# A new start-up for a Mamba-2, MLP and LoRA block: norm scales, weight split and first convolution groups

**Trace summary.** One profiled execution on the slowest core, in us unless ns is written; L12 is line 12 of the kernel. 1 busy time (PEld: TensorE's weight loads), 2 busy tenths in 40 slices (PEclk: granted clock), 3 DMA queues, 4 the chain that ended last, 5 costly groups with the idle time before them and its releaser, 6 DMA issues.

```text
span 893.0 us, 10502 instructions
## 1 busy us (share of the span) xinstructions
PE 813.0 (91%) x3618; PEld 651.1 (73%) x3618; DVE 503.3 (56%) x832; ACT 348.3 (39%) x554; POOL 404.5 (45%) x492
## 2 busy tenths in 40 slices
PE   1784999979989899999999999999999999999945
PEld 0563877758768688787788888888888888888834
DVE  5564875785599545434457555537555537333274
ACT  4255547455535656323432323333333323233200
POOL 6125534462443654233436544347544448344233
PEclk9996999989999999999999999999999999999968
DMA  7101000201202241291341434232433242300101
GB/s 272 48 0 47 24 25 25 71 24 48 72 25 95 106 141 36 101 336 48 119 153 42 171 118 142 83 133 83 160 117 111 83 165 102 112 12 12 56 15 48
DMA packets 35029, 79.89 MB, mean 89 GB/s; under 512 B 4257, under 2 KB 4257, under 8 KB 34977
## 3 DMA queue, kind: packets, MB, share of 16 engines
q1 hardware_dynamic: 34976, 79.21, 25.5%
HBM read 70.81 MB, written 8.39 MB: 89 GB/s over the span
## 4 chain that ended last, share of the span: by engine, by line
PE 65%; DVE 4%; POOL 1%; issue 1%; ACT 1%; POOLq 0%; ACTq 0%; DVEq 0%
PE p_in L585 35%; PE p_d L604 4%; PE p_s L604 4%; PE p_st L604 4%; PE p_y L604 4%; PE p_o L563 4%; PE p_o L537 2%; PE p_in L449 2%; PE p_y L499 1%; DVE bn L1392 1%; PE p_o L646 1%; PE p_tr L553 1%; PE p_tr L545 1%; DVE front L1397 1%; PE p_y L526 0%
## 5 line engine op out<-in xcount | busy, mean ns | idle before, releaser
L585 PE MATMUL p_in<-turned_hi,wide 128*128 128x512 f32 x896 | 294.3, 399 | 0.0
L1101 POOL TENSOR_TENSOR wide<-front,wide 128x512 fp32r<-128x512 f32 x112 | 159.7, 1446 | 211.4 <-ACT wide L824 211.4
L585 PEld LDWEIGHTS p_in<-turned_hi,wide 128*128 128x128 f32 x896 | 168.9, 189 | 39.7 <-issue 0.5
L585 PE MATMUL p_in<-turned_lo,wide 128*128 128x512 f32 x448 | 177.0, 395 | 0.0
L1379 DVE TENSOR_TENSOR p_in<-p_in,g 128x512 f32<-128x512 f32 x56 | 39.0, 697 | 140.9 <-PE p_in L585 140.9
L449 PE MATMUL p_in<-turned_hi,wide 128*128 128x512 f32 x320 | 110.5, 411 | 8.3 <-DVE front L1247 7.5
L585 PEld LDWEIGHTS p_in<-turned_lo,wide 128*128 128x128 f32 x448 | 84.6, 189 | 19.3 <-issue 0.5
L449 PEld LDWEIGHTS p_in<-turned_hi,wide 128*128 128x128 f32 x320 | 62.8, 196 | 26.5 <-DVE front L1247 10.7
L840 ACT CAST wide<-p_in 128x512 fp32r<-128x512 f32 x45 | 26.4, 587 | 137.2 <-DVE p_in L1379 130.0
L835 ACT ACTIVATE g<-p_in 128x512 f32<-128x512 f32 x56 | 33.5, 599 | 113.9 <-PE p_in L585 113.8
L449 PE MATMUL p_in<-turned_lo,wide 128*128 128x512 f32 x160 | 65.0, 406 | 0.0
(11 more groups left out here) (249 smaller groups left out, 1589.3 us busy)
## 6 DMA issues: line engine op xcount, KB each, us to landing
front<-gate_up SPq DMA_DIRECT2D x56, 512.0 KB, 4.0
zs<-down SPq DMA_DIRECT2D x28, 256.0 KB, 4.6
xin<-down SPq DMA_DIRECT2D x28, 256.0 KB, 5.4
xin<-x SPq DMA_DIRECT2D x8, 512.0 KB, 4.0
xr<-x SPq DMA_DIRECT2D x16, 256.0 KB, 2.7
h_scratch<-xr SPq DMA_DIRECT2D x16, 256.0 KB, 2.0
front<-h_scratch SPq DMA_DIRECT2D x4, 1024.0 KB, 5.7
xr<-x SPq DMA_DIRECT2D x8, 512.0 KB, 4.5
```

The source lines that it names most:

```text
L585: ins = nc.tensor.matmul(out[:, :], l[:, k, which, :], zts(r, j, k * BT, BT), start=(c == 0), stop=(c == 3 * KD - 1))
L1101: ins = nc.gpsimd.tensor_tensor(gu_lo[n % RING][:, part], gu_raw[n % GU_RAW][:, part], gu_hi[n % RING][:, part].bitcast(F32), ALU.subtract)
```

**Old kernel.**

| what | before |
|---|---|
| median of 3 runs | 897.57 us (894.21 to 901.44) |
| the profiled execution, its own time | 894.85 us |
| its span | 893.0 us |
| PE, PE weight loads busy | 813.0 us (91%), 651.1 us (73%) |
| DVE, ACT, POOL busy | 503.3 us (56%), 348.3 us (39%), 404.5 us (45%) |
| PE busy in the first 75.6 us | 38.10 us |
| PE busy from 120 to 175 us | 53.67 of 55 us |
| one convolution tap on VectorE (48 of them) | 750 ns |
| three taps of a group, in one stretch of the first block | 46.58 to 48.91 us |
| one projection group of 12 matmuls, at full pace | about 2.8 us (61.2 to 64.4 us holds the last one) |

**Reference program.**

```python
x = x + _layernorm(_L0_attn_ref(_layernorm(x), ...))   # RMS norm, Mamba-2, residual, RMS norm, gated MLP, residual
x = x + _layernorm(_L0_ffn_ref(_layernorm(x), ...))    # 512x512 linear with 8 LoRA adapters

h = rmsnorm(hidden_states, ln1_w)
zxbcdt = h @ w_in.T                                    # 512 -> 1284
z, xs, Bs, Cs, dt = split(zxbcdt)                      # 512, 128, 128, 512, 4
xBC = silu(conv1d_causal(concat(xs, Bs, Cs), conv_w) + conv_b)   # 4 taps
dt = softplus(dt + dt_bias)
# chunked scan over 128-row chunks (cumulative decay, scores, state), then gating by silu(z) and w_out
```

**Change tried.** The first block's norm scales are computed in another way. The chain of twelve small operations on GpSimd (two of them powers) becomes two powers on GpSimd and four small operations on VectorE; the second power is taken of a closed form of the variance and no longer of the first one's result. This holds for all blocks. The input weights are no longer scaled in place by VectorE and then split: ScalarE (first two slices) and GpSimd (last two) write the scaled high half straight from the raw weights, and VectorE makes the low half with one scale-and-subtract. The first block's four transposes go to four banks, and its six convolution groups to six banks. The statistics and the scales of the second block move ahead of the first block's taps, and ScalarE normalises the second block between the evacuations of the first; in later blocks GpSimd takes the powers ahead of the low half of the weighted x instead of behind it. The clearing of the state goes from VectorE to GpSimd, and the low half of the output weights is made in four pieces. The core of the diff:

```diff
-        turn_banks = [p_in[0], p_in[1], p_in[0], p_in[1]]
+        first_conv = [p_in[0], p_st, p_o, p_tr, p_d, p_s]
         dt_ps = p_in[1][:, 0:TILES * 2 * HEADS].rearrange("p (u e) -> p u e", u=TILES)
 
-        def bank(g):
+        def bank(j, g):
+            if j == 0 and 1 <= g <= CONV:
+                return first_conv[g - 1]
             return p_in[(g + 1) % 2]
+
+        def turn_bank(j, u):
+            return (p_tr, p_d, p_s, p_y)[u] if j == 0 else p_in[u % 2]
...
                 if g == 0:
                     t.wait_ge(s["zt_lo_made"].sem, s["zt_lo_made"].at(j))
+                elif j == 0 and g <= CONV:
+                    pass
+                elif j == 0 and g < 3 + CONV:
+                    t.wait_ge(s["tap"].sem, s["tap"].at(0, TAPS - 1))
+                    t.wait_ge(s["dt_abs"].sem, s["dt_abs"].at(0))
...
+                        if (j, g) == (0, 1):
+                            t.wait_ge(wi_lo_made.sem, wi_lo_made.at(0, k + 1))
...
+            t.wait_ge(consts.sem, consts.at(0, 4))
             for u in range(TILES):
                 turn(0, u)
-            t.wait_ge(wi_lo_made.sem, wi_lo_made.at(0, KD))
-            t.wait_ge(wi_lo_pool.sem, wi_lo_pool.at(0, 2))
+            t.wait_ge(wi_hi_pool.sem, wi_hi_pool.at(0, 2))
+            t.wait_ge(wi_hi_made.sem, wi_hi_made.at(0, 2))
+            t.wait_ge(wdt_made.sem, wdt_made.at(0, 1))
             project(0, 0)
             project(0, 1)
...
             def split_w(k):
-                a.wait_ge(win_scaled.sem, win_scaled.at(0, k + 1))
-                nc.scalar.copy(wi_hi[:, k, :], wv[:, k, 0:NW])
-                nc.scalar.copy(wdt[:, k, 0:HEADS], wv[:, k, NW:D_PROJ]).then_inc(wi_hi_made.sem, 1)
-
-            for k in range(KD):
-                split_w(k)
+                a.wait_ge(win_in[k].sem, win_in[k].at(0, 16))
+                a.wait_ge(ln1_in.sem, ln1_in.at(0, 16))
+                nc.scalar.activation(wi_hi[:, k, :], wv[:, k, 0:NW], ACT.Identity, scale=ln1_sb[:, k:k + 1])
+                nc.scalar.activation(wdt[:, k, 0:HEADS], wv[:, k, NW:D_PROJ], ACT.Identity, scale=ln1_sb[:, k:k + 1])\
+                    .then_inc(wi_hi_made.sem, 1)
+
+            split_w(0)
+            split_w(1)
             for u in range(TILES):
...
-            for g in range(2, 2 + CONV - 1):
-                evacuate(0, g)
+            evacuate(0, 2)
             a.wait_ge(wout_in.sem, wout_in.at(0, 16))
             nc.scalar.copy(wo_flat[0], zs[:, ZS:ZS + HEADS * D_MODEL]).then_inc(wo_hi_made.sem, 1)
-            for g in range(1 + CONV, NG):
+            evacuate(0, 3)
+            for u in range(HALF):
+                normalise(1, u)
+            evacuate(0, 4)
+            for u in range(HALF, TILES):
+                normalise(1, u)
+            for g in range(5, 3 + CONV):
                 evacuate(0, g)
             silu(0, 0, 5)
             silu(0, 5, 1)
             split_b(0, 0)
             split_c(0, 0)
+            evacuate(0, 9)
             split_state(0, 0)
-            for u in range(TILES):
-                normalise(1, u)
+            evacuate(0, 10)
...
+            nc.gpsimd.memset(state[:, :, :, :], 0.0).then_inc(zeroed.sem, 1)
...
+            def powers(j):
+                outs = [lz[:, 0, :]] + ([lnk[:, 2 * j * TILES:(2 * j + 1) * TILES]] if j < BLOCKS else [])
+                for n, out in enumerate(outs):
+                    g.wait_ge(s["ln_ready"].sem, s["ln_ready"].at(j, n + 1))
+                    if n == 0:
+                        g.wait_ge(s["normed"].sem, s["normed"].at(j - 1))
+                    nc.gpsimd.tensor_tensor(out, lt[:, n, :], mhalf[:, :], ALU.pow).then_inc(s["ln_pow"].sem, 1)
...
+                if q == 1 and i + 2 <= BLOCKS:
+                    powers(i + 2)
                 if keeps_state(i, q):
                     low_xs(i, q)
-                if q == 1 and i + 2 <= BLOCKS:
-                    norm_scales(i + 2)
...
             g.wait_ge(consts.sem, consts.at(0, 5))
-            norm_scales(0)
-            wv = cx[:, 0:KD * D_PROJ].rearrange("p (k n) -> p k n", k=KD)
-            for k in range(1, KD, 2):
-                g.wait_ge(wi_hi_made.sem, wi_hi_made.at(0, k + 1))
-                nc.gpsimd.tensor_tensor(wi_lo[:, k, :], wv[:, k, 0:NW], wi_hi[:, k, :].bitcast(F32), ALU.subtract)\
-                    .then_inc(wi_lo_pool.sem, 1)
+            powers(0)
+            g.wait_ge(ln1_in.sem, ln1_in.at(0, 16))
+            for k in (2, 3):
+                g.wait_ge(win_in[k].sem, win_in[k].at(0, 16))
+                nc.gpsimd.tensor_scalar(wi_hi[:, k, :], wv[:, k, 0:NW], ln1_sb[:, k:k + 1], 1.0, ALU.mult, ALU.mult)
+                nc.gpsimd.tensor_scalar(wdt[:, k, 0:HEADS], wv[:, k, NW:D_PROJ], ln1_sb[:, k:k + 1], 1.0, ALU.mult, ALU.mult)\
+                    .then_inc(wi_hi_pool.sem, 1)
+            powers(1)
             spread(0, 0)
             mask(0, 0)
             g.wait_ge(wo_hi_made.sem, wo_hi_made.at(0, 1))
-            nc.gpsimd.tensor_tensor(wo_flat[1], zs[:, ZS:ZS + HEADS * D_MODEL], wo_flat[0].bitcast(F32), ALU.subtract)\
-                .then_inc(wo_lo_made.sem, 1)
+            for h in range(HEADS):
+                ins = nc.gpsimd.tensor_tensor(wo_lo[:, h, :], zs[:, ZS + h * D:ZS + (h + 1) * D], wo_hi[:, h, :].bitcast(F32),
+                                              ALU.subtract)
+            ins.then_inc(wo_lo_made.sem, 1)
             low_b(0, 0)
             low_c(0, 0)
-            norm_scales(1)
...
+            def prepare_scales(j):
+                mean, var = mv[:, :, 0], mv[:, :, 1]
+                v.wait_ge(s["mean_var"].sem, s["mean_var"].at(j))
+                if j == BLOCKS:
+                    nc.vector.tensor_tensor(lt[:, 1, :], mean, mean, ALU.mult).then_inc(s["ln_step"].sem, 1)
+                    v.wait_ge(s["ln_step"].sem, 1)
+                    nc.vector.scalar_tensor_tensor(out=lt[:, 0, :], in0=lt[:, 1, :], scalar=EPS, in1=var, op0=ALU.add,
+                                                   op1=ALU.add).then_inc(s["ln_ready"].sem, 1)
+                else:
+                    nc.vector.tensor_scalar(lt[:, 0, :], var, 1.0 + EPS, EPS * EPS, ALU.mult, ALU.add)\
+                        .then_inc(s["ln_ready"].sem, 1)
+                    nc.vector.tensor_scalar(lt[:, 1, :], var, EPS, None, ALU.add).then_inc(s["ln_ready"].sem, 1)
+
+            def finish_scales(j):
+                mean = mv[:, :, 0]
+                rstd, m2 = (lnk[:, (2 * j + n) * TILES:(2 * j + n + 1) * TILES] for n in range(2))
+                for n, (scale, shift) in enumerate(((lz[:, 0, :], lz[:, 1, :]), (rstd, m2))):
+                    v.wait_ge(s["ln_pow"].sem, s["ln_pow"].at(j, n + 1))
+                    nc.vector.scalar_tensor_tensor(out=shift, in0=mean, scalar=-1.0, in1=scale, op0=ALU.mult, op1=ALU.mult)\
+                        .then_inc(s["ln_scale"].sem, 1)
...
+                if q == 1 and i + 2 < BLOCKS:
+                    finish_scales(i + 2)
...
-            nc.vector.memset(state[:, :, :, :], 0.0).then_inc(zeroed.sem, 1)
             stats(0)
-
+            prepare_scales(0)
+            finish_scales(0)
             v.wait_ge(ln1_in.sem, ln1_in.at(0, 16))
             wv = cx[:, 0:KD * D_PROJ].rearrange("p (k n) -> p k n", k=KD)
 
-            def scale_w(k):
-                v.wait_ge(win_in[k].sem, win_in[k].at(0, 16))
-                nc.vector.tensor_scalar(wv[:, k, :], wv[:, k, :], ln1_sb[:, k:k + 1], None, ALU.mult)\
-                    .then_inc(win_scaled.sem, 1)
-
             def low_w(k):
-                v.wait_ge(wi_hi_made.sem, wi_hi_made.at(0, k + 1))
-                if k % 2 == 0:
-                    nc.vector.tensor_tensor(wi_lo[:, k, :], wv[:, k, 0:NW], wi_hi[:, k, :].bitcast(F32), ALU.subtract)
-                nc.vector.tensor_tensor(wdt[:, k, HEADS:], wv[:, k, NW:D_PROJ], wdt[:, k, 0:HEADS].bitcast(F32), ALU.subtract)\
+                if k < 2:
+                    v.wait_ge(wi_hi_made.sem, wi_hi_made.at(0, k + 1))
+                else:
+                    v.wait_ge(wi_hi_pool.sem, wi_hi_pool.at(0, k - 1))
+                nc.vector.scalar_tensor_tensor(out=wi_lo[:, k, :], in0=wv[:, k, 0:NW], scalar=ln1_sb[:, k:k + 1],
+                                               in1=wi_hi[:, k, :].bitcast(F32), op0=ALU.mult, op1=ALU.subtract)\
                     .then_inc(wi_lo_made.sem, 1)
 
-            scale_w(0)
-            scale_w(1)
+            def low_wdt():
+                v.wait_ge(wi_hi_pool.sem, wi_hi_pool.at(0, 2))
+                for k in range(KD):
+                    ins = nc.vector.scalar_tensor_tensor(out=wdt[:, k, HEADS:], in0=wv[:, k, NW:D_PROJ],
+                                                         scalar=ln1_sb[:, k:k + 1], in1=wdt[:, k, 0:HEADS].bitcast(F32),
+                                                         op0=ALU.mult, op1=ALU.subtract)
+                ins.then_inc(wdt_made.sem, 1)
+
             low_w(0)
-            scale_w(2)
-            scale_w(3)
             low_w(1)
```

(78 more changed lines are left out.)

5 lines of the change are left out of this document (2 added, 3 removed).

**After the run.** Change in run time: -3.3%.

| | before | after |
|---|---|---|
| median | 895.89 us (892.03 to 901.44, 4 runs) | 864.36 us (863.01 to 865.85, 4 runs) |
| ratio | 1 | 0.9666, 95% interval 0.9633 to 0.9698 |
| span of the profiled execution | 893.0 us | 861.3 us |
| PE busy, whole span | 813.0 us (91%) | 806.2 us (94%) |
| PE busy, first 50 us | 24.63 us | 35.33 us |

The kernel is 31.5 us faster: the way that was forecast, but by more than the range of 868 to 884 us allowed. One run of the kernel before that was made beside the experiments, 947.8 us at a mean granted clock of 0.837, was in a slower state and is left out of all figures here.

What follows compares the result with a forecast made beforehand. The prediction took an unoverlapped chain over all engines to bound the start, and PE the rest. Saving 21.6 us up to block 1's turn, 1 for an unpaused PE and 0 later, it wrote 897.6 - 22.5 = 875 us, range 868 to 884.

Steps and rivals of the forecast that it cites:

- the one that was argued: Up to block 1's turn nothing overlaps, PE busy 38.1 of 75.6 us; what the start saves should reach the end almost whole.
- the turn would follow the last group at once: Start of block 1: with the second block normalised early, its turn follows the last group; before, PE had stood 11.25 us.
- about 5 us: First block's convolution groups: with six banks PE should run through and end near 54 us, some 5 us more saved.
- the normalise of block 0 as released by the scale chain: Start of block 0: normalise at 17.62 us, released by GpSimd's scale chain; with two powers, scales there near 10.5 us.
- The size of the start: Everything up to the turn of block 1: from 75.6 to about 54 us, 21.6 us saved.
- The first projection: Block 0's first projection: put at 20.5 us instead of 25.32, 4.8 us saved.
- GpSimd's scaled weight slices: Before the first projection: two high-half slices on GpSimd at 2.9 us each, as its subtractions took, ending near 18.5 us.
- The gain in later blocks: Later blocks: ScalarE no longer waits some 4 us for scales, but powers precede the low half of x; counted 0.
- 1 us for a PE that has not stood still: On top of the start's 21.6 us: a PE that has not stood still may give 1 us more.
- The strongest other way: Scaling on GpSimd takes 12 us a slice, first projection near 40 us, kernel near 900 us; no separate chance given.

**Why the prediction was right in direction and too small.**

The main cause is the one that was argued: in the kernel before, PE stood idle for half of the first block's preparation (busy 38.1 of the first 75.6 us), and the change overlaps that preparation (PE is busy 36.0 of the first 50.7 us). The turn of block 1, the transposes with which PE starts on the second block, begins at 50.7 instead of 75.6 us, which is 24.9 of the 31.5 us. Where those come from, by putting single parts of the change back:

- **The order of the second block's preparation: 8.7 us, shown.** With the Silu, the scales and the normalise of block 1 put back behind all projection groups of block 0, the kernel took 873.1 instead of 864.4 us, and PE stood 8.0 us ahead of block 1. The prediction said that the turn would follow the last group at once. In the changed kernel it does.
- **Six banks for the convolution groups: 7.4 us, shown.** With two banks the kernel took 871.8 us, and PE waited for the convolution taps again, up to 2.4 us at a time. The prediction had put this at about 5 us.
- **The start up to the first projection: 7.2 us in the trace, 3.7 of them in the kernel's time.** With the old weight split and the old chain for block 0's scales (twelve small GpSimd operations) both put back the kernel took 868.1 us; with the weight split alone 868.7; with the chain alone 865.4. The prediction read the normalise of block 0 as released by the scale chain, which is what the trace of before showed. But in that trace ScalarE's weight split ended only 1.8 us ahead of the normalise, so the chain alone could bring little more than that; it is the weight split that carries this part.
- With each of the three put back the turn came 7.6, 7.1 and 7.2 us later, which makes 21.9 of the 24.9 us if they simply add; that they add was not tried. The rest fits the second block's long chain (4.8 us before; two powers in 2.5 us with the order put back), which was not tried either, and neither were the smaller parts of the change by themselves.

Two steps failed.

**The size of the start, put at 21.6 us, was 24.9.** The prediction added the turn of block 1 up to about 54 us; it came at 50.7. The first projection was put at 20.5 us, because GpSimd's scaled weight slices were costed at 2.9 us each, from its subtractions of the same size, and were to end near 18.5. They took 1.5 and 1.3 us, with a small piece of 1.5 and 0.3 us behind each, and ended at 16.1: an operation with one tensor input was costed by one with two. The first projection came at 18.2, which is 2.3 of the missing 3.3 us; the groups behind it took 32.6 us up to the turn instead of 33.5. The Trainium skill (GPSIMD Engine Reference, section Engine selection) says that GpSimd runs two-input elementwise work about twice as slowly as VectorE and one-input work roughly at line rate. The traces agree: on 128x1280 the subtraction took GpSimd 2.9 us and VectorE 1.5, and the scaling, with its one tensor input, took GpSimd 1.3 to 1.5.

**The gain in later blocks, counted as 0, was 6.3 us.** Between the first chunk and the last of the scan the two traces differ by 6.3 us, 4.8 of them in two stretches with the same matmuls: before, one ran at a mean granted clock of 0.85 and took 23.5 us, where after it ran at 1.00 and took 17.7, and its neighbour went the other way by 1.0. All runs of before had a mean clock of 0.966 to 0.975, those of after 0.979 to 0.981. Span times mean clock moves from between 865.1 and 869.3 us to between 843.2 and 846.3, some 22 us; the other 9 are, by this estimate, time at half clock, part of which was the pause of 11 us ahead of block 1 itself. So the prediction's 1 us for a PE that has not stood still was the term that was too small. By the same estimate the order of the second block's preparation is worth 6.1 us and the six banks 4.4, so their 8.7 and 7.4 hold some of the clock too. (The prediction's own terms, 21.6 and 1, make 22.6, written as 22.5.)

That the scales of later blocks are behind the 6.3 us is shown for 1.1 to 1.4 us of waiting and not for the clock. The old chain there puts three wide GpSimd products beside six small VectorE operations, which then take 3.7 us instead of 1.2. PE's pause behind them was 3.65 us in the kernel before and 3.90 with only the later chains put back, against 2.5 in five kernels with the new ones; in the trace of the changed kernel it was 1.0, and there the clock had fallen shortly before. Behind the two long pauses the clock stood at half for 6.8 us, but behind the same pause of 2.5 us it fell in three traces and not in two. With the later chains put back the kernel took 867.7 us, but two of four runs took 864.3 and 865.3, as the changed kernel does, and the other two, 870.1 and 871.0, were granted a mean clock of 0.973 and 0.975 where those had 0.979 and 0.978. What makes the clock fall in one run of a kernel and not in another stays open; so does the remainder of the sum, since the parts put back one by one (8.7, 7.4, 3.7 and 3.3) make 23.1 of 31.5 us, and no two of the first three were put back together.

The strongest other way, scaled slices of 12 us on GpSimd, a price for which the prediction named no row, was off by a factor of eight.

**What to carry to other kernels.**

Where a serial start hangs on a chain over several engines, look for what would be second: here the scale chain released the normalise, but the weight split ended only 1.8 us sooner, and beside the old weight split the short chain brought nothing that could be seen in the kernel's time (868.7 us with the short chain, 868.1 with the old one). Cost an operation by a row with the same number of tensor inputs on that engine (here 1.3 to 1.5 us with one, 2.9 with two). Where PE's pauses are closed, count the clock as a term of its own: here it gave, by the estimate above, some 9 of the 31.5 us, in part in later stretches. And before work is moved on GpSimd, look at what VectorE does in the same microseconds: six small operations took three times as long beside it.

**What the runs showed of the hardware that was not expected.**

In these traces VectorE's copies and scalings stood still while GpSimd ran a wide subtraction. The copy of the convolution's history, 36 elements a partition, in the kernel before, with GpSimd's operation that ran beside it, and in the changed kernel, where that subtraction is over by then:

```profile
55.20 4.61 POOL L1202 TENSOR_TENSOR turned_lo<-zs,turned_hi 128x2048 fp32r<-128x2048 f32 x1 [12.16 <-ACT turned_hi L967]
```

```profile
55.70 4.15 DVE L1252 COPY front<-front 128x36 f32<-128x36 f32 x1
```

```profile
43.49 0.19 DVE L1264 COPY front<-front 128x36 f32<-128x36 f32 x1
```

4.15 us against 0.19 us for the same copy, and it ends when GpSimd's operation does. VectorE's taps, which read one input from PSUM, were not held up: in the changed kernel two of them took 1.54 us from 38.88 us on, beside a subtraction of 1.31 us on GpSimd that began at 39.08. The Trainium skill (SBUF — State Buffer, section SBUF: two separate sides) calls the pair of memory ports that VectorE and GpSimd share an exclusive lock, held for a whole instruction: the one that comes second doesn't slow down, it waits. The trace agrees: the copy's 4.15 us reach from its issue to the end of the subtraction, at 59.8 us, and with the old weight split put back two scalings of 0.9 us on VectorE took 4.31 us beside a subtraction of 3.59 on GpSimd.
